# The row sum of a layer norm moves from VectorE to ScalarE, and a paired wait is merged

**Profile.** One profiled execution on the slowest core, in us unless ns is written; L12 is line 12 of the kernel. 1 busy time (PEld: TensorE's weight loads), 2 busy tenths in 40 slices (PEclk: granted clock), 3 DMA queues, 4 the chain that ended last, 5 costly groups with the idle time before them and its releaser, 6 DMA issues.

```text
span 3171.9 us, 41479 instructions; the slowest of 8 cores (3147.5 to 3171.9 us)
## 1 busy us (share of the span) xinstructions
PE 2460.4 (78%) x14265; PEld 1332.2 (42%) x14265; DVE 630.3 (20%) x1673; ACT 934.4 (29%) x1639; POOL 590.1 (19%) x1071
## 2 busy tenths in 40 slices
PE   3577746788854599977999878886449997799986
PEld 1223222222211377733877422221117775278752
DVE  3332243111125500020000011111460002010010
ACT  1100010699950122210222039996002221022210
POOL 1100010000000033323333320000003332333333
PEclk8688867788865699989999988887559998999999
DMA  4222223000000199979999980000009997999999
GB/s 115 67 47 40 34 71 102 29 4 4 3 3 1 66 359 353 357 258 385 362 357 354 353 300 4 4 4 3 1 1 343 360 350 248 391 349 359 339 335 348
DMA packets 161920, 591.80 MB, mean 187 GB/s; under 512 B 20920, under 2 KB 23096, under 8 KB 157368
## 3 DMA queue, kind: packets, MB, share of 16 engines
q0 software_dynamic: 151344, 552.14, 51.1%
q1 hardware_dynamic: 10376, 37.01, 3.4%
HBM read 325.23 MB, written 8.39 MB: 105 GB/s over the span
## 4 chain that ended last, share of the span: by engine, by line
PE 58%; DVE 13%; DMA 12%; ACT 8%; issue 8%; DVEq 1%; ACTq 0%; SPq 0%; POOL 0%; POOLq 0%
PE pAB L696 13%; PE pAB L687 13%; DMA warena<-wd 8%; ACT arena L464 7%; PE pCD L290 5%; PE pAB L290 5%; PE pE L476 4%; PE pAB L444 4%; PE pCD L658 3%; PE pF L476 3%; PE pAB L561 2%; DMA warena<-wg 2%; DVE stat L193 2%; PE pT L232 2%; PE pF L658 2%
## 5 line engine op out<-in xcount | busy, mean ns | idle before, releaser
L687 PE MATMUL pAB<-ln_fm,warena 128*128 128x256 bf16 x4096 | 491.4, 273 | 12.7 <-DMA warena<-wg 9.6
L696 PE MATMUL pAB<-ln_fm,warena 128*128 128x256 bf16 x4096 | 489.7, 273 | 9.8 <-DMA warena<-wu 9.3
L677 POOL DMA_DIRECT2D warena<-wg x256 | 136.3, 532 | 1732.2 <-PE pAB L687 1037.5
L687 PEld LDWEIGHTS pAB<-ln_fm,warena 128*128 128x128 bf16 x4096 | 397.8, 98 | 123.7 <-issue 40.2
L696 PEld LDWEIGHTS pAB<-ln_fm,warena 128*128 128x128 bf16 x4096 | 399.3, 98 | 61.2 <-issue 14.7
L464 ACT ACTIVATE arena<-pAB,bias_s 128x512 bf16<-128x512 f32 x512 | 370.0, 723 | 47.2 <-PE pCD L451 44.7
L464 ACT ACTIVATE arena<-pCD,bias_s 128x512 bf16<-128x512 f32 x512 | 372.0, 727 | 0.0
L444 PE MATMUL pAB<-q_fm,k_fm 64*128 64x512 bf16 x512 | 221.0, 441 | 128.4 <-ACT arena L464 123.1
L703 ACT ACTIVATE gtmp<-pAB,sg_s 128x256 bf16<-128x256 f32 x256 | 121.5, 474 | 565.4 <-PE pAB L696 516.0
L711 DVE TENSOR_TENSOR arena<-gtmp,utmp 128x256 bf16<-128x256 bf16 x256 | 75.0, 293 | 1059.0 <-ACT utmp L707 1059.0
L476 PE MATMUL pE<-arena,v_tm 128*65 128x512 bf16 x512 | 231.4, 452 | 0.0
(11 more groups left out here) (117 smaller groups left out, 2073.6 us busy)
## 6 DMA issues: line engine op xcount, KB each, us to landing
warena<-wd POOLq DMA_DIRECT2D x512, 512.0 KB, 6.0
warena<-wg POOLq DMA_DIRECT2D x256, 512.0 KB, 3.9
warena<-wu POOLq DMA_DIRECT2D x256, 512.0 KB, 4.8
xstage<-x SPq DMA_DIRECT2D x16, 1024.0 KB, 5.0
warena<-wqt POOLq DMA_DIRECT2D x16, 512.0 KB, 5.5
x<-x SPq DMA_DIRECT2D x8, 1024.0 KB, 13.9
y<-x SPq DMA_DIRECT2D x8, 1024.0 KB, 4.9
warena<-wkt POOLq DMA_DIRECT2D x8, 512.0 KB, 5.5
```

What stands on the lines that cost most here:

```text
L687: ttg = P.do("t", lambda e, it=it, wb=wb, c=c: e.matmul(pA[0:128, 0:256], wgb[wb][:, c, :], ln2_fm[:, c, 0:256], start=(c == 0), stop=(c = ...
L696: ttu = P.do("t", lambda e, it=it, wb=wb, c=c: e.matmul(pB[0:128, 0:256], wub[wb][:, c, :], ln2_fm[:, c, 0:256], start=(c == 0), stop=(c = ...
```

**Starting point.**

| | us |
|---|---|
| two timed runs | 3183.87 and 3330.77 (median 3257.32) |
| profiled execution | 3173.83 |
| its span, slowest core | 3171.9 |
| PE / ACT / DVE / POOL busy | 2460.4 / 934.4 / 630.3 / 590.1 |
| attention's exponentials (L464), busy | 370.0 + 372.0 |
| the row sums (L193), 24 of them | 2.28 each, 2% of the chain that ended last |

**Computes.**

```python
def _layernorm(x, axis=-1, eps=1e-5):
    m = jnp.mean(x, axis=axis, keepdims=True)
    v = jnp.var(x, axis=axis, keepdims=True)
    return (x - m) / jnp.sqrt(v + eps)
...
q = x @ Wq.T; k = x @ Wk.T; v = x @ Wv.T          # x is the normed input
scores = jnp.einsum('bsqhd,bthd->bqhst', qh, kh) * scale
probs = jax.nn.softmax(scores, axis=-1)
a_dot = jnp.einsum('bqhst,bthd->bsqhd', probs, vh)
...
out = a_dot * (1.0 - w) + a_mem * w
...
x = x + attn(_layernorm(x), ...)
x = x + ffn(_layernorm(x), ...)
```

**Modification.** The first layer norm's row sum is done by ScalarE (a Copy into a scratch part of x1 that accumulates its row sum) instead of VectorE. The first load into x1 waits for the last of these. The second layer norm keeps its form. In attention, the exponentials of both score tiles wait for the second of the two score products.

```diff
-        def emit_ln_stats(src_ap, slot, waits_in, war_lnstage):
+        def emit_ln_stats(src_ap, slot, waits_in, war_lnstage, sum_on_s=False):
             b = slot * 8
             s_ = lambda k: stat[:, b + k:b + k + 1]
-            tv1 = P.do("v", lambda e: e.reduce_sum(s_(0), src_ap, axis=AX.X),
-                       waits=waits_in + [war_lnstage], relax=True, inc=True)
+            if sum_on_s:
+                tv1 = P.do("s", lambda e: e.activation(x1[:, 0, :], src_ap,
+                           AF.Copy, accum_out=s_(0)),
+                           waits=waits_in + [war_lnstage], inc=True)
+                P.lastj = tv1
+            else:
+                tv1 = P.do("v", lambda e: e.reduce_sum(s_(0), src_ap, axis=AX.X),
+                           waits=waits_in + [war_lnstage], relax=True, inc=True)
...
-                tv3 = emit_ln_stats(xstage[:, sl, :], sl, [t_x[i]], war_lnst[sl])
+                tv3 = emit_ln_stats(xstage[:, sl, :], sl, [t_x[i]], war_lnst[sl],
+                                    sum_on_s=True)
...
-                    waits=[t_y[loc]] if p == 1 else [], stream="a%d" % loc))
+                    waits=[t_y[loc]] if p == 1 else
+                          ([P.lastj] if loc == 0 else []), stream="a%d" % loc))
...
-                                waits=[ttSA if st == 0 else ttSB, t_bias, wslot,
+                                waits=[ttSB, t_bias, wslot,
                                        war_arena_p2], relax=True, inc=True)
```

**Effect.** The kernel now needs 1.1% less time.

| | before | change |
|---|---|---|
| median of the timed runs, us | 3200.34 | 3142.2 |
| ratio to before, 95% interval | | 0.9887 (0.9874 to 0.9901) |
| profiled execution: time, us | 3173.83 | 3147.54 |
| its spans, mean of the 8 cores, us | 3163.4 | 3127.9 |
| slowest core's span, us | 3171.9 | 3146.0 |

The ratio leaves out executions in which one die ran at a lower clock than the other; that is why it does not equal the quotient of the medians. It means 1.13% of about 3,178 us, some 36 us, where 27 us were forecast. The mean of the eight spans fell by 35.5 us.

A forecast was written before the change was run, and what follows sets the result against it. VectorE's in-order work between projections was taken to bound the first norm, ScalarE the exponentials. Terms 29.4 - 3.1 + 2.45 - 1.7, about 27 us, from about 3,178 us gave 3,150 us, between 3,118 and 3,185.

The forecast's parts named there:

- The main cause: First layer norm: the row sum leaves VectorE's in-order work, so a tile in the steady run loses the whole 2.45 us.
- ScalarE had the room: First layer norm: ScalarE, idle there, ends both passes at about 465.7, before VectorE's cast ends at 467.15.
- Steady tiles: First layer norm, tiles 2 to 7 and 10 to 15: twelve tiles lose 2.45 us each, 29.4 us.
- The unhidden tiles: First two tiles at the start, no projection to hide in: sums serial on ScalarE cost about 1.6 and 1.5 us more.
- tiles 8 and 9: First two tiles of the second half: tile 8 gains 2.45 us, its pass running early; tile 9 loses 1.7.
- Attention did not move: Attention: exponentials stay 0.57 us apart, bound by ScalarE; waiting for the second score product adds about 0.01 us.
- a gain from the merged waits: Attention, rival at one in five: 1024 exponentials without their own wait give 0.02 us each, another 20 us.
- the load of x: Load that now waits for the last sum: not needed before the combination, so it costs nothing.
- The step that was mis-sized: Stages behind the first norm: the sum of about 27 us held no term for a change in their length.
- The feared way back: Later stages: lower granted TensorE clock; one per cent of the remaining 2,600 us gives back all 27 us, near 3,185 us.

**Why the prediction was right, and what it missed.**

**The main cause is as forecast: a 2.45 us sum left VectorE's in-order list in every steady tile.** VectorE summed tile i after it had cast V of tile i-2, and the copies of tile i-1's transposes, which TensorE needed for its next projection, stood behind that sum. From the start of the cast to the start of the statistics took 3.06 us before and 0.61 us after. The measured ratio is 0.9887 (0.9874 to 0.9901). With the sum moved alone, the kernel took 3142.13 us in its one profiled execution, like the whole change (3142.2). With the whole change and VectorE's sum put back as idle work, the ratio to before was 1.0007 (0.9992 to 1.0023): the gain was gone. With the sum made twice in the kernel before, the ratio was 1.012 (1.0085 to 1.0154), a loss about as large as the gain.

**ScalarE had the room, as forecast.** Its two passes ended 2.0 us before the cast began in the tile shown (404.39 against 406.37), and 2.7 before it ended. The forecast put the latter at about 1.5 us, from a tile with a shorter projection (4.83 us against 5.72), and counted the reading of the first accumulator as time of its own, where the second pass in fact starts 1.91 us after the first.

**Steady tiles: 29.4 us forecast, 30.1 measured in the wait itself, 32.4 in the stage.** The stretch from a V cast to the next transposes' copy fell from 4.62 to 2.12 us in the mean of the twelve steady tiles. The two runs of eight V casts fell by 16.3 and 16.1 us. The other 2.3 us are shorter transposes and projections, at a granted clock of 0.73 to 0.74 over these runs where it was 0.66 to 0.67 before.

**The unhidden tiles: 3.1 us forecast for the start, 2.5 measured** (23.9 against 21.4 us from the first statistics to the first V cast). With the first two tiles' sums on VectorE it was 21.5 us. For tiles 8 and 9 a gain of 0.75 us was forecast; on core 7 the stretch from the last key norm of the first half to the first V cast of the second fell by 0.5 us, from 19.47 to 18.98.

**Attention did not move, as forecast.** One chance in five had been given to a gain from the merged waits. With the waits merged alone the ratio was 1.0002 (0.9984 to 1.002), and exponentials stayed 0.57 us apart. Nor did the load of x cost anything that shows, which now waits for the last sum: with the sum moved alone, what follows the first exponential took 2586.1 us, against 2586.6 before.

**The step that was mis-sized is that the stages behind the norm would keep their length.** The sum had 27 us in all, and none of them came from a change in the length of another stage. The mean of the spans fell by 35.5. Of the excess of 8.5 us, 3.6 lie in the norm's own tiles (29.9 us against 26.3 forecast: the runs of V casts less the start). The other 4.9 lie behind it: the stage of queries and keys in the middle fell by 5.4 us, where 0.75 were forecast for tiles 8 and 9, and the keys' stage before attention by 2.7, with no instruction of their matmuls changed, while all that follows took 2.5 us more. These figures come from one execution of each kernel, and the middle stage varies: over all executions profiled with its old code it took 253.6 us in the mean of fourteen cores (two at a granted clock of 0.75 to 0.77 left out), with its new code 249.1 in the mean of sixteen, and single cores ranged from 238.6 to 263.4 and from 238.1 to 258.2.

The cause of these lengths is TensorE's clock, which is at 2.4 GHz or at half of it in these stages on all but those two cores. In the queries' stage on core 7 of the change it was at half for 17.1 of 171.1 us, on core 3 of the same execution for 51.2 of 186.2. The windows of core 7 in the middle of the queries show it; first the change, then the kernel with the first two tiles' sums of each half on VectorE (window, length, TensorE busy and count, granted clock, DMA share, GB/s):

```profile
220.00:230.00 10.00, 7.76 (x34) 1.00 0.31 52
230.00:240.00 10.00, 7.76 (x34) 1.00 0.33 54
240.00:250.00 10.00, 7.76 (x34) 1.00 0.32 52
```

```profile
220.00:230.00 10.00, 9.07 (x34) 0.83 0.32 52
230.00:240.00 10.00, 7.33 (x20) 0.66 0.32 54
240.00:250.00 10.00, 7.33 (x27) 0.83 0.30 52
```

Both kernels run the same code there, and DMA moves about as much in both (50 to 54 GB/s). One has the full clock and 34 matmuls in each window, the other falls to the lower level for part of each and gets down to 20 matmuls. The queries' stage took 171.1 us on core 7 of the change and 183.2 us in the other, and with three idle sums put ahead of it 183.2 us on all cores.

What TensorE does before the clock falls stands in the timeline of the stage. After each pair of query products it waits twice for VectorE, which norms them; one round of core 7 of the change:

```profile
144.17 7.07 PE L296 MATMUL pAB<-arena,warena 128*128 128x512 bf16 x32
152.98 0.38 PE L263 MATMUL pF<-sqs,blk_s 128*2 128x512 bf16 x1 [1.74 <-DVE sqs L259]
154.28 0.38 PE L263 MATMUL pF<-sqs,blk_s 128*2 128x512 bf16 x1 [0.93 <-DVE nmax L266]
154.59 7.08 PE L296 MATMUL pCD<-arena,warena 128*128 128x512 bf16 x32
```

All 52 falls of the clock in this stage, on the eight cores of the change, came 2.3 to 4.3 us after such a break began, but 120 breaks brought only these 52. Which breaks do goes with the start of the stage against the clock's last rise, to a few hundredths of a microsecond. In the change and the kernel with the sum moved alone, the last V cast came 2.39 to 2.42 us after that rise on twelve cores, and the stage took 169.8 to 171.1 us; on the other four it came 2.42 to 2.43 us after it, and the stage took 186.2. In the two variants with 183.2 us it came 2.27 to 2.33 us after it on all sixteen cores. In the kernel before it came 1.11 or 2.20 to 2.36 us after it, and the stage took 169.8 to 185.9 us. So the excess behind the norm is not earned by the change, and it was luck that it helped: it came with the moment at which the stages began, and an edit that is better by 2.4 us at the start lost 13 us there. The Trainium skill says, in "TensorE: Matmul & The Clock Gate", Part 1, that the window in which the chip watches this engine is not reset when a kernel starts, so that the point at which the clock changes depends on where in it the first matmul lands. The traces agree in so far as the same matmuls got the full clock or not with nothing changed but their start.

**The feared way back did not happen.** The forecast named a lower clock in later stages, which would have given back all 27 us (and a time near 3,185 us, where its own terms, 3,178 less 27 plus 26, make 3,177). The granted clock behind the first exponential was 0.874 in the mean of the cores, against 0.871 before. All that follows the first exponential took 2589.1 us against 2586.6. With the sum moved alone it took 2586.1, and with both edits but the first two tiles' sums on VectorE 2586.4, so neither edit explains these 2.5 us; they look like scatter (single cores lie between 2582 and 2591 us before and between 2583 and 2595 with the change), which no repeated profile settles.

What stays open: no run moved the start of the queries' stage by itself, or took the norm's breaks out of it. That the breaks bring the falls, and that a shift of hundredths of a microsecond decides, is read from the traces and not shown by an edit.

**What to carry to other kernels.**

Where an engine with an in-order list serves a ping-pong with TensorE, look at what stands ahead of the piece that TensorE waits for; moving a long, early-ready operation to an idle engine takes its full length off each round, if the idle engine ends before the round's last wait. The same move costs where nothing runs beside it, so price the first rounds by themselves. And read a gain of some microseconds against the lengths of stages that the edit does not touch: here they moved by 8 us in the change and by 13 us in a variant, and where the two are to be told apart, a single profiled core is not enough.

**What the runs showed of the hardware that was not expected.**

- Identical matmul work has a few lengths that come back to a tenth of a microsecond, not a spread. The queries' stage took 171.1 us on six cores and 186.2 us on two cores of the same execution of the changed kernel, and 183.2 us on all eight in another kernel, with TensorE busy for 130.9 or 143.1 us on core 7 at a granted clock of 0.95 or 0.88. Of the 64 cores in the eight profiled executions, 12 took 171.1 us and 20 took 183.2.
- The reading of ScalarE's accumulator (0.19 us) does not hold up the next pass: two 128x2048 passes with a row sum started 1.91 us apart, each 1.91 or 1.90 us long.
- A wait taken off ScalarE's list between two exponentials did not shorten the 0.57 us from one start to the next.
- More waiting between projections did not slow them: with the sum made twice they took 5.81 us on core 7, against 5.99 us in the kernel before.
